# The value products of a head in two runs of four quads instead of six runs of one or two

## The chip, the cores and the metric

The kernel runs on one core of one Trainium2 chip. The metric is the device time of that core in microseconds (us). Three runs of the kernel before gave 2127.32, 2124.14 and 2127.29 us; their median is 2127.29 us. One further execution was profiled. It took 2123.39 us, and its span from the first to the last instruction is 2121.6 us. A difference is given as microseconds of the whole program unless it says "per head".

## The reference: four graph layers, the last one with attention

Four graph layers follow each other, each with a residual and a layer norm, on `x` (4096 x 128) and a dense 4096 x 4096 adjacency. The change touches only the last one, a masked attention with four heads of 32 channels:

```python
attn = jnp.einsum('nhc,mhc->hnm', q, k) / np.float32(np.sqrt(C))
mask = adj == 0.0
neg = jnp.where(mask[None], -jnp.inf, attn)
m = jnp.max(neg, axis=-1, keepdims=True)
e = jnp.where(mask[None], 0.0, jnp.exp(neg - m))
denom = jnp.sum(e, axis=-1, keepdims=True)
alpha = e / denom
out = jnp.einsum('hnm,mhc->hnc', alpha, v)
out = jnp.transpose(out, (1, 2, 0)).reshape(n, C * H)
x_r = x @ Ws + bs
beta = jax.nn.sigmoid(jnp.concatenate([out, x_r, out - x_r], axis=-1) @ Wb)
return beta * x_r + (1.0 - beta) * out
```

(The guards for rows without a neighbour are cut from the quotation.)

## The kernel before

The last stage works on 16 blocks of 256 rows of `n` (index `jj`), each with 4 heads (`h`) and each head with 2 tiles of 128 rows (`i`). So there are 128 steps `s` of one tile each, eight to a block, and 64 heads. A step with `i == 0` is called even here and one with `i == 1` odd. The order of each engine's work is written out by hand in the `step3` functions; semaphores alone connect the engines. In step `s` the engines work on three tiles at once: the scores of tile `s`, the exponentials of tile `s-1`, and the transposes of tiles `s-1` and `s-2`.

The work of one tile, and the short names that the text uses for it:

- **S0 to S3** (L773, TensorE): the scores against 1024 columns each, two matmuls of 512 columns into `pair[k % 2]`. `pair` has two buffers, so S2 waits until VectorE has read S0, and so on, across steps too.
- **m0 to m3** (L1463, VectorE): `masked` scales a quarter, adds the mask, writes it to `score[s % 2]` and keeps its maximum. Then `negmax` (L1513) makes the negative maximum of the row.
- **E0, E1** (L1019, ScalarE): the exponential of each half of the row, in place, in the next step.
- **T0 to T7** (L792, TensorE): the transposes of a quad, four blocks of 128 x 128, into one of three PSUM buffers. Quads 2 and 5, and quad 7 of an even tile, go to `turned[2]` and are copied by VectorE; the others go to `turned[0]` and `turned[1]` in turn and are copied by ScalarE (the table `take`). A transpose waits until the copy before it in its buffer is over: with two buffers on ScalarE's side, the second last copy; with one on VectorE's side, the last.
- **C0 to C7** (L1028 on ScalarE, L1471 on VectorE): the copies of the quads into `probt`.
- **V** (L809, TensorE): the value products of a head, for both its tiles together. A quad is four products, each with 32 columns of weights in its own quarter of the array, so that they run side by side. The profile counts two matmuls for each, eight for a quad.
- **N** (L818, TensorE) adds up the four quarters of a head after ScalarE has copied them to `headt` (L1040), and `att` (L1508, VectorE) divides by the sum of the exponentials (`dsum` L1491, reciprocal L1497).

TensorE's `step3` sets where the products stand. In an odd step they are quads 0 and 1, then 2, 3, and 4 and 5 of the current head, and in the following even step quad 6 and quad 7: six runs. ScalarE's `step3`, which the change leaves alone, goes in this order: E0 of tile `s-1`, in an even step `headt`, then C4, C6 (and C7 where it is ScalarE's) of tile `s-2`, then E1 of tile `s-1`, then C0, C1, C3 of tile `s-1`:

```python
if tile(jj, s - 2):
    out_of_psum(jj, s - 2, range(4, QUADS))
if tile(jj, s - 1):
    exps(jj, s - 1, 1)
    out_of_psum(jj, s - 1, range(4))
```

VectorE's `step3` has in one head of four, after step 3 of a block, the four dot products of the gate (L1521, L1524) ahead of the next tile's m0, and in another, after step 5, the block's last arithmetic (L1531 to L1544).

Of the kernel before, what the change touches and what calls it, by code (L numbers as in the profile page):

```python
# [42 lines left out]
HT = HW // P  # L43
# [50 lines left out]
def graph_layers(nc, a):  # L94
    ctx = ExitStack()
    with ctx:
# [245 lines left out]
        QUADS = NT // 4  # L342
# [12 lines left out]
        def tile(jj, s):  # L355

            return not isinstance(jj, int) or 0 <= STEPS * jj + s < STEPS * HC
# [8 lines left out]
        def counts(jj, tiles, quads):  # L366

            at = {}
            for s in tiles:
                for q in quads:  # L370
                    who, n = order(jj, s, q)
                    at[who] = n + 1
            return at
# [189 lines left out]
        def _(pe):  # L563
# [202 lines left out]
            def scores3(jj, h, i, k):  # L766
                s = STEPS * jj + HT * h + i
                if k == 0 and i == 0:
                    pe.wait_ge(q_in[h], 32 * (jj + 1))
                wait(pe, sc3_out, NQ * s + k - 1)  # L770
                for half_ in range(2):
                    m = slice(k * QW + half_ * CW, k * QW + (half_ + 1) * CW)
                    mm = pe.matmul(pair[k % 2][:, half_ * CW:(half_ + 1) * CW], qs[h][:, i * P:(i + 1) * P],  # L773
                                   keys[h][:, m], start=True, stop=True)
                mm.then_inc(sc3_mm, 1)
# [46 lines left out]
            def step3(jj, s):  # L822

                h, i = divmod(s, HT)

                def scores(k):
                    if tile(jj, s):
                        scores3(jj, h, i, k)

                def turns(lag, quads):
                    if tile(jj, s - lag):
                        turns3(jj, s - lag, quads)

                def products(lag, quads):
                    if tile(jj, HT * (h - lag)):
                        values(jj, h - lag, quads)

                scores(0)
                turns(2, (3,))  # L840
                if i == 1:
                    products(1, (0, 1))
                turns(2, (4,))
                if i == 0:
                    products(2, (6,))
                turns(2, (5,))
                scores(1)
                if i == 0:
                    products(2, (7,))
                if i == 1:  # L850
                    products(1, (2,))
                turns(2, (6,))
                scores(2)
                if i == 1:
                    products(1, (3,))
                turns(2, (7,))
                turns(1, (0,))
                scores(3)
                turns(1, (2,))
                if i == 0 and tile(jj, HT * (h - 2)):  # L860
                    head_natural(jj, h - 2)
                turns(1, (1,))
                if i == 1:
                    products(1, (4, 5))

            pe.wait_ge(pp_act, PPA * NC)
            pe.wait_ge(pp_dve, PPD * NC)
            for s in range(STEPS):
                step3(0, s)
# [307 lines left out]
        def _(dve):  # L1177
# [272 lines left out]
            def masked(jj, b, s, k):  # L1450
                h, i = divmod(s, HT)
                sg = STEPS * jj + s
                dve.wait_ge(sc3_mm, NQ * sg + k + 1)
                if h == 0:
                    dve.wait_ge(mask_done, HT * NQ * jj + NQ * i + k + 1)
                if not (isinstance(jj, int) and STEPS * jj + s < 2):
                    at = counts(jj, (s - 2,), (2 * k, 2 * k + 1))
                    if "act" in at:
                        dve.wait_ge(turn_a, at["act"])
                    if "dve" in at:  # L1460
                        dve.wait_ge(turn_d, at["dve"])
                m = slice(k * QW, (k + 1) * QW)
                dve.tensor_tensor_reduce(score[s % 2][:, m], pair[k % 2][:, :], masks[b][i][:, m], float(C) ** -0.5, -3.0e38,  # L1463
                                         ALU.add, ALU.max, qmax3[:, s % 2, k:k + 1]).then_inc(sc3_out, 1)
# [9 lines left out]
            def step3(jj, b, s):  # L1474
                h, i = divmod(s, HT)
                live = tile(jj, s)

                def out(lag, q):
                    if isinstance(jj, int) and (jj, s, lag) == (0, 1, 1):
                        projections_over(dve)  # L1480
                    if tile(jj, s - lag):
                        out_of_psum(jj, s - lag, q)

                group = i == 0 and tile(jj, HT * (h - 2))
                gg, hd = HEADS * jj + h - 2, (h - 2) % HEADS
                if live:
                    masked(jj, b, s, 0)
                out(2, 5)
                if group:
                    dve.wait_ge(exp3, 2 * HT * (gg + 1))  # L1490
                    dve.scalar_tensor_tensor(dsum[:, hd, :], den3[:, hd, 0, :], 1e-30, den3[:, hd, 1, :],  # L1491
                                             ALU.max, ALU.add).then_inc(dinv_chain, 1)
                if live:
                    masked(jj, b, s, 1)
                if group:
                    dve.wait_ge(dinv_chain, 2 * gg + 1)
                    dve.reciprocal(dinv[:, hd, :], dsum[:, hd, :]).then_inc(dinv_chain, 1)  # L1497
                out(2, 7)
                if live:
                    masked(jj, b, s, 2)  # L1500
                out(1, 2)
                if group:
                    dve.wait_ge(head_nat, gg + 1)
                    dve.wait_ge(dinv_chain, 2 * (gg + 1))
                    if hd == 0:
                        wait(dve, diff_pool, 2 * jj)
                    for i2 in range(HT):
                        dve.tensor_scalar(att_v[:, i2, :, hd], sums[:, C * i2:C * i2 + C],  # L1508
                                          dinv[:, hd, i2:i2 + 1], None, ALU.mult).then_inc(att_done, 1)
                if live:  # L1510
                    masked(jj, b, s, 3)
                    dve.wait_ge(sc3_out, NQ * (STEPS * jj + s + 1))
                    dve.tensor_reduce(negmax3[:, s % 2:s % 2 + 1], qmax3[:, s % 2, :], AX.X, ALU.max, negate=True)\  # L1513
                        .then_inc(max3, 1)
                if s == 3 and tile(jj, -1):

                    dve.wait_ge(att_done, HEADS * HT * jj)
                    dve.wait_ge(rest_loaded, 16 * jj)
                    for i2 in range(HT):
                        m = slice(i2 * D, (i2 + 1) * D)  # L1520
                        dve.tensor_tensor_reduce(dot_o[:, :], att[:, m], gate_out[:, :], 1.0, 0.0,  # L1521
                                                 ALU.mult, ALU.add, dots[:, 0, i2:i2 + 1]).then_inc(dots_done, 1)
                        dve.wait_ge(dots_done, 4 * (jj - 1) + 2 * i2 + 1)
                        dve.tensor_tensor_reduce(dot_o[:, :], rest_in[:, 0, m], gate_skip[:, :], 1.0, dots[:, 0, i2:i2 + 1],  # L1524
                                                 ALU.mult, ALU.add, dots[:, 1, i2:i2 + 1]).then_inc(dots_done, 1)
                        dve.wait_ge(dots_done, 4 * (jj - 1) + 2 * i2 + 2)
                if s == 5 and tile(jj, -1):

                    fin.round(jj - 1)
                    dve.wait_ge(gate_act, jj)  # L1530
                    fin.link(dve.tensor_scalar(dots[:, 3, :], dots[:, 2, :], 1.0, None, ALU.add))  # L1531
                    fin.link(dve.reciprocal(dots[:, 4, :], dots[:, 3, :]))
                    dve.wait_ge(diff_pool, 2 * jj)
                    wait(dve, rstd_pool[3], 4 * (jj - 1))
                    for i2 in range(HT):
                        m = slice(i2 * D, (i2 + 1) * D)
                        fin.add(dve.scalar_tensor_tensor(res3[:, m], diff[:, m], dots[:, 4, i2:i2 + 1], base[:, m],
                                                         ALU.mult, ALU.add))
                    fin.sync()
                    for i2 in range(HT):  # L1540
                        fin.add(dve.bn_stats(stats[:, i2, :], res3[:, i2 * P:(i2 + 1) * P]))
                    fin.sync()
                    for i2 in range(HT):
                        fin.add(dve.bn_aggr(mv[:, i2, :], stats[:, i2, :]))  # L1544
                    fin.done()
# [54 lines left out]
```

## Time and profile before

| what | value |
| --- | --- |
| median of three runs | 2127.29 us |
| profiled execution | 2123.39 us (span 2121.6 us) |
| TensorE matmul busy | 2062.3 us (97%) |
| VectorE busy | 1756.0 us (83%) |
| ScalarE busy | 1343.5 us (63%) |
| GpSimd busy | 699.6 us (33%) |
| mean granted TensorE clock | 0.991 |
| value products (L809), matmuls busy | 300.2 us, 4096 matmuls |

The busy time of matmuls is a union of spans whose ends are modelled: two spans can overlap, and a TensorE that is busy all the time is not at its peak. A row of the timeline gives the start of a stretch of like instructions, how long it lasts from its first start to its last end, the engine, the line, and in brackets the idle time of that engine just before, with who ended it. Because ends overlap, the working below goes from start to start. The last stage begins near 1037 us.

### The profile page before, as it was taken

Reading aid. Unit: us, or ns where it says so; the run is one execution under the profiler, and the core shown is the slowest. Engines: PE = TensorE matmul, PEld = TensorE weight load, DVE = VectorE, ACT = ScalarE, POOL = GpSimd, SP = SyncE. Lnnn points to the kernel's source line nnn. Section 1 sums busy time; section 2 is a strip of 40 time slices with the busy share of each in tenths; the row PEclk is TensorE's granted clock in tenths of the full one; section 3 lists DMA queues with packets and bytes.
Section 4 is the critical chain, followed back from the end, with each engine's and each line's share of the span. In section 5 each row is a group of like instructions: output and inputs, shape, how many; then the busy total and the mean of one; then the engine's idle time right before and its main releaser. Section 6 shows DMA issues by size and latency. Waiting matters only on the chain.

```text
span 2121.6 us, 36635 instructions
## 1 busy us (share of the span) xinstructions
PE 2062.3 (97%) x14080; PEld 1463.5 (69%) x14080; DVE 1756.0 (83%) x3583; ACT 1343.5 (63%) x1651; POOL 699.6 (33%) x384
## 2 busy tenths in 40 slices
PE   8999899979999999999899999999999999999997
PEld 3444588858888888887566666666666666666664
DVE  5998889967888888886788888888888888888885
ACT  0000277844444554552588888888888888888886
POOL 1333233220000000003544454544545446454421
PEclk9999999999999999999999999999999999999999
DMA  9888899957776777765522232222322223222200
GB/s 364 314 301 294 290 337 350 366 199 258 279 263 248 274 265 253 264 203 174 191 78 63 88 95 61 85 59 92 95 61 84 59 93 95 61 80 63 94 11 6
DMA packets 104621, 366.64 MB, mean 173 GB/s; under 512 B 9088, under 2 KB 31104, under 8 KB 100352
## 3 DMA queue, kind: packets, MB, share of 16 engines
q1 hardware_dynamic: 103680, 362.20, 49.4%
q8 instruction: 112, 1.84, 0.3%
q0 software_dynamic: 768, 2.10, 0.3%
q14 instruction: 61, 0.50, 0.1%
HBM read 353.78 MB, written 10.49 MB: 172 GB/s over the span
## 4 chain that ended last, share of the span: by engine, by line
PE 81%; DVE 10%; POOL 3%; ACT 2%; issue 2%; DMA 1%; SPq 1%; DVEq 0%; ACTq 0%; POOLq 0%
PE turned L792 21%; PE sums L809 11%; PE pair L773 11%; PE pair L608 10%; PE turned L671 5%; PE turned L680 5%; PE sums L680 5%; DVE low L1236 3%; PE pair L575 3%; PE pair L573 3%; PE pair L574 3%; DVE score L1463 2%; PE sums L818 1%; POOL rstd L1071 1%; POOL var_e L1069 1%
## 5 line engine op out<-in xcount | busy, mean ns | idle before, releaser
L792 PEld LDWEIGHTS turned<-ident,score 128*128 128x128 f32 x4096 | 458.6, 142 | 195.7 <-issue 105.7
L792 PE MATMUL turned<-ident,score 128*128 128x128 f32 x4096 | 588.6, 279 | 1.7 <-ACT probt L1028 1.6
L1019 ACT ACTIVATE score<-score,negmax 128x2048 f32<-128x2048 f32 x256 | 515.0, 2012 | 27.4 <-DVE negmax L1513 27.4
L1028 ACT COPY probt<-turned 128x512 f32<-128x512 f32 x704 | 396.0, 588 | 125.7 <-PE turned L792 122.7
L773 PE MATMUL pair<-keys,qs 128*128 128x512 f32 x1024 | 369.2, 442 | 5.5 <-DVE qmax L1463 3.1
L1471 DVE COPY probt<-turned 128x512 f32<-128x512 f32 x320 | 220.4, 689 | 133.1 <-PE turned L792 132.9
L1069 POOL TENSOR_SCALAR var_e<-mv 128x2 f32<-128x2 f32 (+1 forms) x48 | 40.1, 835 | 879.2 <-DVE mv L1405 460.9
L1463 DVE CUSTOM_DVE_ANT_0 score<-pair,mask 128x1024 f32<-128x1024 f32 x256 | 311.4, 1218 | 10.9 <-PE pair L773 7.8
L1463 DVE CUSTOM_DVE_ANT_0 score<-pair,xb 128x1024 f32<-128x1024 f32 x256 | 311.8, 1218 | 10.2 <-PE pair L773 8.7
L809 PE MATMUL sums<-probt,xa 128*32 128x256 f32 x4096 | 300.2, 388 | 0.0
L1126 POOL TENSOR_SCALAR mask<-rows 128x1024 bf16<-128x1024 f32 x64 | 233.2, 3644 | 99.6 <-DMA rows<-in_adj_rows 95.8
L1126 POOL TENSOR_SCALAR xb<-rows 128x1024 bf16<-128x1024 f32 x64 | 233.3, 3645 | 77.3 <-DMA rows<-in_adj_rows 73.2
L1360 DVE SCALAR_TENSOR_TENSOR mix<-cols,dis,turned 128x256 f32<-128x256 f32 x512 | 222.4, 477 | 38.2 <-PE turned L671 36.4
L608 PE MATMUL pair<-raw,xa 128*128 128x512 f32 x512 | 224.1, 599 | 8.3 <-DMA raw<-in_adj_cols 8.3
L1202 DVE CUSTOM_DVE_ANT_0 prob<-pair,rows,scal 128x1024 f32<-128x1024 f32 x128 | 164.0, 1283 | 52.6 <-PE pair L575 52.6
L963 ACT ACTIVATE prob<-prob,negmax 128x4096 f32<-128x4096 f32 x32 | 118.9, 3715 | 110.1 <-DVE negmax L1206 110.1
L608 PEld LDWEIGHTS pair<-raw,xa 128*128 128x128 f32 x512 | 97.6, 192 | 128.4 <-issue 120.1
L773 PEld LDWEIGHTS pair<-keys,qs 128*128 128x128 f32 x1024 | 154.7, 191 | 37.7 <-issue 26.9
L809 PEld LDWEIGHTS sums<-probt,xa 128*32 128x32 f32 x4096 | 93.9, 108 | 124.0 <-issue 101.5
L967 ACT ACTIVATE prob<-prob,nrm 128x4096 f32<-128x4096 f32 x32 | 118.9, 3716 | 66.6 <-DVE nrm L1373 66.6
L671 PE MATMUL turned<-ident,prob 128*128 128x128 f32 x1024 | 154.7, 274 | 2.5 <-ACT prob L967 2.0
L671 PEld LDWEIGHTS turned<-ident,prob 128*128 128x128 f32 x1024 | 127.8, 141 | 37.3 <-ACT prob L967 3.1
(139 smaller groups left out, 2737.2 us busy)
## 6 DMA issues: line engine op xcount, KB each, us to landing
raw<-in_adj_cols SPq DMA_DIRECT2D x128, 1024.0 KB, 5.2
rows<-in_adj_rows SPq DMA_DIRECT2D x32, 2048.0 KB, 7.5
cols<-in_adj_cols SPq DMA_DIRECT2D x128, 512.0 KB, 4.7
rows<-in_adj_rows SPq DMA_DIRECT2D x128, 512.0 KB, 4.6
qs<-q_dram SPq DMA_DIRECT2D x128, 64.0 KB
q_dram<-q_out SPq DMA_DIRECT2D x8, 512.0 KB, 4.8
rest_in<-rest_dram SPq DMA_DIRECT2D x16, 256.0 KB, 2.7
xa<-in_x SPq DMA_DIRECT2D x4, 512.0 KB, 10.8
```

What stands on the lines that cost most here:

```text
L608: mm = pe.matmul(o, xa[:, d], raw[:, slot(g), :, m, :], start=(t == 0), stop=(t == NT - 1))
L671: mm = pe.transpose(turned[slot][:, m * HW + i * P:m * HW + (i + 1) * P], prob[b][i][:, t * P:(t + 1) * P], ident[:, :])
L680: mm = pe.matmul(mix_sums[b][:, 0:HW], xa[:, t * D:(t + 1) * D], mix[(2 * v + s) % 4][:, m, :], start=(t == 0), stop=(t == NT - 1))
L773: mm = pe.matmul(pair[k % 2][:, half_ * CW:(half_ + 1) * CW], qs[h][:, i * P:(i + 1) * P], keys[h][:, m], start=True, stop=True)
L792: mm = pe.transpose(turned[slot][:, m * P:(m + 1) * P], score[s % 2][:, t * P:(t + 1) * P], ident[:, :])
L809: mm = pe.matmul(sums[C * m:C * m + C, 0:HW], xa[:, t * D + C * h:t * D + C * h + C], probt[:, t, :], start=(q == 0), stop=(q == QUADS - 1))
L1019: act.activation(score[s % 2][:, m], score[s % 2][:, m], ACT.Exp, bias=negmax3[:, s % 2:s % 2 + 1], accum_out=den3[:, h, half_, i:i + 1]). ...
L1028: act.copy(probt[:, 4 * q:4 * q + 4, i * P:(i + 1) * P], turned[take[s % STEPS, q][1] % 2][:, :].rearrange("p (m n) -> p m n", m=4))\
L1126: pool.tensor_scalar(masks[b][i][:, k * QW:(k + 1) * QW], rows3[k % 2][:, :], 0.0, MASKED, ALU.is_equal, ALU.mult).then_inc(mask_done, 1)
L1360: ins = dve.scalar_tensor_tensor(mix[(2 * v + s) % 4][:, m, :], cols2[v % 4][:, 2 * s + m, :], dis[:, t:t + 1], turned[slot][:, m * HW:(m ...
L1463: dve.tensor_tensor_reduce(score[s % 2][:, m], pair[k % 2][:, :], masks[b][i][:, m], float(C) ** -0.5, -3.0e38, ALU.add, ALU.max, qmax3[:, ...
L1471: dve.tensor_copy(probt[:, 4 * q:4 * q + 4, i * P:(i + 1) * P], turned[2][:, :].rearrange("p (m n) -> p m n", m=4)).then_inc(ev_d, 1)
```

## The change

In TensorE's `step3` the six runs become two. Quads 4 to 7 of the head before are one run in the even step, between T3 and S1. Quads 0 to 3 of the current head are one run in the odd step, behind S1. T6 and T7 now follow each other directly behind S2, with T0 of the next tile behind them, and nothing stands behind T1 at the end of the odd step. On VectorE the copy C5 moves from before m1 to behind it, and C7 from before m2 to behind it. The number of instructions is the same on every engine.

```diff
+                natural = i == 0 and tile(jj, HT * (h - 2))
                 scores(0)
                 turns(2, (3,))
-                if i == 1:
-                    products(1, (0, 1))
-                turns(2, (4,))
                 if i == 0:
-                    products(2, (6,))
+                    products(2, range(4, QUADS))
+                    scores(1)
+                    turns(2, (4,))
+                else:
+                    turns(2, (4,))
+                    scores(1)
+                    products(1, range(4))
                 turns(2, (5,))
-                scores(1)
-                if i == 0:
-                    products(2, (7,))
-                if i == 1:
-                    products(1, (2,))
-                turns(2, (6,))
                 scores(2)
-                if i == 1:
-                    products(1, (3,))
-                turns(2, (7,))
+                turns(2, (6, 7))
                 turns(1, (0,))
                 scores(3)
                 turns(1, (2,))
-                if i == 0 and tile(jj, HT * (h - 2)):
+                if natural:
                     head_natural(jj, h - 2)
                 turns(1, (1,))
-                if i == 1:
-                    products(1, (4, 5))
...
                 if live:
                     masked(jj, b, s, 0)
-                out(2, 5)
                 if group:
                     dve.wait_ge(exp3, 2 * HT * (gg + 1))
                     dve.scalar_tensor_tensor(dsum[:, hd, :], den3[:, hd, 0, :], 1e-30, den3[:, hd, 1, :],
...
                     dve.wait_ge(dinv_chain, 2 * gg + 1)
                     dve.reciprocal(dinv[:, hd, :], dsum[:, hd, :]).then_inc(dinv_chain, 1)
-                out(2, 7)
+                out(2, 5)
                 if live:
                     masked(jj, b, s, 2)
+                out(2, 7)
                 out(1, 2)
```

TensorE from S0 of an even step on, before (`pair` rows are scores, `turned` rows transposes, `sums` rows value products; here S0, T3, T4, quad 6, T5, S1, quad 7, T6, S2):

```order
L773 MATMUL pair0<-keys0,qs0 128x512 x2
L792 MATMUL turned1<-ident,score0 128x128 x4
L792 MATMUL turned0<-ident,score0 128x128 x4
L809 MATMUL sums<-probt,xa 32x256 x4
L792 MATMUL turned2<-ident,score0 128x128 x4
L773 MATMUL pair1<-keys0,qs0 128x512 x2
L809 MATMUL sums<-probt,xa 32x256 x4
L792 MATMUL turned1<-ident,score0 128x128 x4
L773 MATMUL pair0<-keys0,qs0 128x512 x2
```

The same stretch after the change (S0, T3, quads 4 to 7, S1, T4, T5, S2, T6):

```order
L773 MATMUL pair0<-keys1,qs1 128x512 x2
L792 MATMUL turned0<-ident,score0 128x128 x4
L809 MATMUL sums<-probt,xa 32x256 x16
L773 MATMUL pair1<-keys1,qs1 128x512 x2
L792 MATMUL turned1<-ident,score0 128x128 x4
L792 MATMUL turned2<-ident,score0 128x128 x4
L773 MATMUL pair0<-keys1,qs1 128x512 x2
L792 MATMUL turned0<-ident,score0 128x128 x4
```

Here S1 has moved behind all four quads, and T4, T5 behind S1.

TensorE at the end of an odd step before, from S2 over quad 3, T7, T0, S3, T2, T1 and quads 4 and 5 to S0 and T3 of the next step:

```order
L773 MATMUL pair0<-keys0,qs0 128x512 x2
L809 MATMUL sums<-probt,xa 32x256 x4
L792 MATMUL turned1<-ident,score1 128x128 x4
L792 MATMUL turned0<-ident,score0 128x128 x4
L773 MATMUL pair1<-keys0,qs0 128x512 x2
L792 MATMUL turned2<-ident,score0 128x128 x4
L792 MATMUL turned1<-ident,score0 128x128 x4
L809 MATMUL sums<-probt,xa 32x256 x8
L773 MATMUL pair0<-keys1,qs1 128x512 x2
L792 MATMUL turned0<-ident,score0 128x128 x4
```

And after, from S2 over T6, T7, T0, S3, T2, T1 to S0 and T3:

```order
L773 MATMUL pair0<-keys1,qs1 128x512 x2
L792 MATMUL turned1<-ident,score1 128x128 x4
L792 MATMUL turned0<-ident,score1 128x128 x4
L792 MATMUL turned1<-ident,score0 128x128 x4
L773 MATMUL pair1<-keys1,qs1 128x512 x2
L792 MATMUL turned2<-ident,score0 128x128 x4
L792 MATMUL turned0<-ident,score0 128x128 x4
L773 MATMUL pair0<-keys2,qs2 128x512 x2
L792 MATMUL turned1<-ident,score0 128x128 x4
```

T6 has moved behind S2, so that T6, T7 and T0 use ScalarE's two buffers three times in a row, and the run of quads 4 and 5 is gone from between T1 and S0.

VectorE in an even step before (m0, C5, `dsum`, m1, reciprocal, C7, m2, C2):

```order
L1463 ISA score0,qmax3<-pair0,xb 128x1024
L1463 ISA qmax3 128x1
L1471 COPY probt<-turned2 128x4x128
L1491 SCALAR_TENSOR_TENSOR dsum<-den3 128x2
L1463 ISA score0,qmax3<-pair1,xb 128x1024
L1463 ISA qmax3 128x1
L1497 RECIPROCAL dinv<-dsum 128x2
L1471 COPY probt<-turned2 128x4x128
L1463 ISA score0,qmax3<-pair0,xb 128x1024
L1463 ISA qmax3 128x1
L1471 COPY probt<-turned2 128x4x128
```

And after (m0, `dsum`, m1, reciprocal, C5, m2, C7 and C2, `att`, m3; the lines are six lower now):

```order
L1457 ISA score0,qmax3<-pair0,xb 128x1024
L1457 ISA qmax3 128x1
L1484 SCALAR_TENSOR_TENSOR dsum<-den3 128x2
L1457 ISA score0,qmax3<-pair1,xb 128x1024
L1457 ISA qmax3 128x1
L1490 RECIPROCAL dinv<-dsum 128x2
L1465 COPY probt<-turned2 128x4x128
L1457 ISA score0,qmax3<-pair0,xb 128x1024
L1457 ISA qmax3 128x1
L1465 COPY probt<-turned2 128x4x128 x2
L1502 TENSOR_SCALAR att<-sums,dinv 128x32 x2
L1457 ISA score0,qmax3<-pair1,xb 128x1024
```

C5 and C7 now each stand one quarter later, and both behind a quarter that waits for its scores.

## Rows read from the trace of the kernel before

**Rows 1.** Busy time by stretch: us, then each engine's busy us (instructions), clock, DMA.

```profile
1160.00:2100.00 940.00, 938.22 (x8378) 630.72 (x8377) 800.14 (x1747) 805.93 (x1147) 447.42 (x203) 1.00 0.24 73
```

**Rows 2.** Groups of that stretch: count | busy us, mean ns | idle before.

```profile
L809 PE MATMUL sums<-probt,xa 128*32 128x256 f32 x3624 | 266.0, 388 | 0.0
```

**Rows 3.** Timeline, TensorE, end of an even step into the odd one.

```profile
1601.69 0.73 PE L773 MATMUL pair<-keys,qs 128*128 128x512 f32 x2
1602.36 0.66 PE L792 MATMUL turned<-ident,score 128*128 128x128 f32 x4
...
1603.61 0.71 PE L773 MATMUL pair<-keys,qs 128*128 128x512 f32 x2
1604.16 0.60 PE L792 MATMUL turned<-ident,score 128*128 128x128 f32 x4
1604.69 1.07 PE L809 MATMUL sums<-probt,xa 128*32 128x256 f32 x16
1605.69 1.09 PE L792 MATMUL turned<-ident,score 128*128 128x128 f32 x8
1606.54 0.71 PE L773 MATMUL pair<-keys,qs 128*128 128x512 f32 x2
1607.18 0.64 PE L809 MATMUL sums<-probt,xa 128*32 128x256 f32 x8
1607.75 0.66 PE L792 MATMUL turned<-ident,score 128*128 128x128 f32 x4
1608.16 0.71 PE L773 MATMUL pair<-keys,qs 128*128 128x512 f32 x2
```

**Rows 4.** Timeline, VectorE, the same stretch.

```profile
1600.41 1.22 DVE L1463 CUSTOM_DVE_ANT_0 score<-pair,mask 128x1024 f32<-128x1024 f32 x1
...
1601.63 0.67 DVE L1471 COPY probt<-turned 128x512 f32<-128x512 f32 x1
...
1603.36 0.68 DVE L1471 COPY probt<-turned 128x512 f32<-128x512 f32 x1
...
1604.28 1.21 DVE L1463 CUSTOM_DVE_ANT_0 score<-pair,mask 128x1024 f32<-128x1024 f32 x1
...
1608.91 1.23 DVE L1463 CUSTOM_DVE_ANT_0 score<-pair,mask 128x1024 f32<-128x1024 f32 x1 [0.26 <-PE pair L773]
```

**Rows 5.** Timeline, all engines, end of that odd step.

```profile
1609.38 1.09 PE L792 MATMUL turned<-ident,score 128*128 128x128 f32 x8
...
1610.07 0.59 ACT L1028 COPY probt<-turned 128x512 f32<-128x512 f32 x1 [1.04 <-PE turned L792]
...
1610.55 2.01 ACT L1019 ACTIVATE score<-score,negmax 128x2048 f32<-128x2048 f32 x1
1610.77 1.04 PE L792 MATMUL turned<-ident,score 128*128 128x128 f32 x8
...
1611.41 0.69 DVE L1471 COPY probt<-turned 128x512 f32<-128x512 f32 x1 [1.26 <-PE turned L792]
...
1612.55 1.07 ACT L1028 COPY probt<-turned 128x512 f32<-128x512 f32 x2
...
1613.32 1.07 PE L792 MATMUL turned<-ident,score 128*128 128x128 f32 x8
```

**Rows 6.** Timeline, the program's last steps, where the order thins out.

```profile
2100.93 1.08 ACT L1028 COPY probt<-turned 128x512 f32<-128x512 f32 x2
...
2101.58 0.66 PE L792 MATMUL turned<-ident,score 128*128 128x128 f32 x4 [0.79 <-ACT probt L1028]
...
2106.50 1.93 PE L809 MATMUL sums<-probt,xa 128*32 128x256 f32 x32
```

**Rows 7.** Timeline, VectorE, a step with the gate's dot products: negmax, next m0.

```profile
1596.37 0.16 DVE L1513 TENSOR_REDUCE negmax<-qmax 128x1 f32<-128x5 f32 x1
...
1598.60 1.22 DVE L1463 CUSTOM_DVE_ANT_0 score<-pair,mask 128x1024 f32<-128x1024 f32 x1
```

## The prediction, made before the changed kernel was run

> **What bounds the kernel now.** I read the stretches first. In 940 us of the last stage TensorE's matmuls are busy 938 us at a clock of 1.00; VectorE is busy 800 and ScalarE 806 us [rows 1]. The groups of the same stretch count 3624 value matmuls [rows 2]; a head has 64, so this is 56.6 heads, 16.60 us for one. Then the timeline, start to start. TensorE goes from one stretch to the next without a pause beyond its own overheads; the other two wait for it (1.04 us before one copy, 1.26 before another [rows 5]). So TensorE's own list of work sets the pace today, and the reader would expect that fewer stops on it give time back. But ScalarE and VectorE are at 86% and 85%, each in a fixed order, and TensorE's transposes wait for copies. What matters is how long the longest closed circle of such waits is in the new order, against 16.60.
>
> **What the change removes.** Going into and out of a run of value products costs something beyond the products. Two further quads lengthen a run by 1.93 - 1.07 = 0.86 us [rows 6, 3], 0.43 each. A run of one takes 0.57 from its start to the next start, a run of two 1.00 [rows 3]: 0.14 over. S to a run is 0.64 where S to a transpose is 0.55, T4 to a run 0.53 [rows 3], another 0.09. So at least 0.23 us for each run, and four fewer per head: 0.92 us per head, 59 us over 64 heads, if nothing else came late. The new run of four takes 1.00 + 0.86 = 1.86 to the next start.
>
> **What it adds: two waits that the old order covered.** Taken from the same rows, one term for each step from cause to effect:
>
> - a score stretch to the quarter m on VectorE that reads it: 0.75 (1608.16 to 1608.91 [rows 3, 4])
> - m1 with the reciprocal to the copy behind it: 1.22 (1600.41 to 1601.63); a copy with the next quarter to the following copy: 1.73 (1601.63 to 1603.36); C2 with `att` to m3: 0.92 (1603.36 to 1604.28) [rows 4]
> - a quarter to the scores that reuse its buffer: 1.28 (1600.41 to 1601.69 [rows 4, 3])
> - VectorE's copy to the transpose that reuses its buffer: 0.73 (1601.63 to 1602.36 [rows 4, 3])
> - a transpose to its copy: 0.64 (1610.77 to 1611.41 [rows 5])
> - on ScalarE a copy to the next instruction: 0.48, an exponential to the next copy: 2.00 (1610.07, 1610.55, 1612.55 [rows 5]); a copy to the transpose that reuses its buffer: 0.65 (2100.93 to 2101.58, where the transpose is shown waiting for it [rows 6])
> - TensorE without waiting: S to T 0.55, T to a run 0.53, S to a run 0.64, T behind a run to S 0.41, T to T 0.85 - 0.41 = 0.44 [rows 3].
>
> ScalarE's arm. C7 of an odd tile, then E1, then C0 are one fixed order on ScalarE, and T3 of the next even step reuses C0's buffer. Before, T7 began at 1609.38, C0 at 1612.55, so T3 could start at 1613.20, and TensorE came to it at 1613.32 [rows 5]: 0.12 us of slack, held open by quads 4 and 5 and by T7 being early. In the new order TensorE needs from T6 to that T3 only 2 x 0.44 + 0.41 + 0.55 + 0.44 + 0.41 + 0.55 = 3.24 us, while ScalarE needs 0.64 + 0.48 + 0.48 + 2.00 + 0.65 = 4.25. TensorE waits about 1.0 us, part of it already at T0, which is the third transpose in a row on two buffers. Behind the waiting T3 stand the run of four and S1, and for S1 waits VectorE.
>
> VectorE's arm. In the even step S1 now comes 1.86 us later, and both copies stand behind m1. T7 (an even tile's quad 7 shares VectorE's one buffer with C5) waits for C5, T2 for C7, and m3 stands behind C2, which needs T2. S1 of the odd step needs m3. From the even S1 to the odd S1 this takes 0.75 + 1.22 + 1.73 + 0.73 + 0.64 + 0.92 + 1.28 = 7.27 us. TensorE's own work there is 6.3 to 6.4 (S1, T4, T5, S2, T6, T7, T0, S3, T2, N, T1, S0, T3, T4, with 1.25 from T2 over N and T1 to S0 [rows 3]): about 0.9 us of waiting in three places. What was idle cover before (C5 ran while S1 was computed) is gone.
>
> **The circle.** Both arms lie on one circle, T3 to the next even step's T3:
> T3 to run 0.53, run to S1 1.86, to m1 0.75, to C5 1.22, over m2 to C7 1.73, to T2 0.73, to C2 0.64, over `att` to m3 0.92, to the odd S1 1.28, to the second run 0.64, run to T5 1.86, to S2 0.41, to T6 0.55, to C6 0.64, to C7 0.48, to E1 0.48, to C0 2.00, to T3 0.65. Sum: **17.37 us per head**.
>
> Other waits, followed through the same order with S0 of the even step at 0 and T3 at 1.2, have room: the even m0 ends near 3.05 and m1 starts at 4.35; E0 of the odd step ends near 13.1 and C6 needs ScalarE at 15.0; the last quads of either run are copied some 0.3 us ahead. The DMAs for masks and queries only get more time.
>
> **The closing parts.** In one head of four the gate's dot products put 2.23 us between negmax and the next m0 [rows 7], some 2.1 more than otherwise. The 1.3 us of room ahead of m1 take in part of it, 0.8 stays, and m1 is on the circle. The other closing part is shorter and has no row here; I put it at 0.3. Together 1.1 per four heads, 0.28 per head. The average is then 17.37 + 0.28 = 17.65, against 16.60: **+1.05 us per head**.
>
> **The sum.** The first and last head do not have the full pattern, so 63 heads: +66 us. On the profiled execution's 2123.4 us this gives 2189.6, say **2190 us**, +3.1%. The median of the runs shown is 3.9 us above the profiled execution; I leave the sum on the latter. The circle has eighteen terms, most of them from places where the later one is seen waiting or directly behind. The least sure are the 0.65 (one place), the 0.64 for ScalarE (read on VectorE) and the closing parts. An error of 0.15 to 0.25 us per head is 10 to 16 us, and the forecast's own range is 2174 to 2206.
>
> The extra wait has no row of its own before, so its bounds: from below, no wait is left and only the stops count, 0.92 less per head (2064 us); from above, the closing parts find no room, and the dot products' full 2.1 us and the other's 0.3 fall on the circle: 2.4 per four heads, 0.6 per head instead of 0.28, 2210 us. I take the circle, since each of its terms is a row.
>
> **Rivals.**
>
> *Only the stops count* (faster, 2064 us). This is what the rule of the skill and a TensorE at 99.8% say. It decides if ScalarE and VectorE can run ahead far enough. Against it: they can't run ahead, with two buffers and one, and ScalarE's slack at T3 was 0.12 us. 4%.
>
> *Only ScalarE's arm holds* (a little faster, about 2113 us). If the copies C5 and C7 did not delay T7 and T2, the circle would lose 0.9 to 1.0 us and be near 16.4, 0.15 under today's average with the closing parts. For it: VectorE has 15% idle. Against it: that idle time stands ahead of m1 now, where it helps nobody. 5%.
>
> *Only VectorE's arm holds* (slower by less, about 2146 us). Without the 1.0 us at T3 and T0 an ordinary head would take 16.36, but then the closing parts no longer find room ahead of m1 and cost about 0.6 per head: 16.95, +0.35. It would be so if C0 came earlier than E1 allows; I see no way for that. 9%.
>
> *No difference*: gains and waits cancel within 0.2%, about what a measurement here can tell from no change. 2%.
>
> **How the numbers follow.** The circle 80%, the rivals 4, 5, 9 and 2%. Faster by over 0.2% is 0.09, within 0.2% 0.02, slower 0.89. The range is 2160 to 2212: the forecast's own range, widened for a circle with a few terms wrong, and it leaves out the rivals.
>
> **What would show it.** Right: TensorE's busy time in the last stage falls from 99.8% to about 90%; before a transpose T3 of the even step an idle time of 0.7 with ScalarE's copy named; before T0 of the odd step 0.3 to 0.5 with a copy of ScalarE; before T7 and T2 of the even step 0.3 to 0.4 each with VectorE's copy; before S1 of the odd step 0.2 with VectorE's maximum; a head every 17.4 us and 18.2 with the dot products; two runs per head of 1.93 us. The start until 1037 us unchanged. Wrong: a TensorE still busy throughout with heads every 15.5 us, or an even-step T3 that waits for nothing, or a pause that is long somewhere that this circle does not pass.

## The result: 3.3% slower, and the profile after

| | before | after |
| --- | --- | --- |
| median | 2125.72 us (4 runs, 2124.13 to 2127.32) | 2194.33 us (4 runs, 2193.38 to 2199.14) |
| profiled execution | 2123.39 us | 2193.38 us |
| value matmuls (L809) busy | 300.2 us | 247.6 us |
| a head, mean over 1160 to 2100 us | 16.60 us | 17.74 us |
| an ordinary head (without a closing part), one run of quads 0, 1, ... to the next | 16.52 us | 17.54 us (17.51 to 17.55) |

The ratio is 1.0327, with a 95% interval of 1.0308 to 1.0346. The prediction was 2190 us, range 2160 to 2212, slower with 0.89. Ratios here and below leave out slow executions: there was one, 7932.79 us, of the kernel before, next to e8, e9 and e10.

The stretches of after, with the columns of [rows 1]. In the first 1037 us TensorE is busy within 2 us of what it was (the first line here is of the kernel before). The same 940 us of the last stage now hold a TensorE that is idle 72 us of them.

```profile
0.00:1037.00 1037.00, 996.64 (x4608) 748.15 (x4608) 846.02 (x1599) 432.21 (x355) 185.60 (x152) 0.99 0.78 277
...
0.00:1037.00 1037.00, 998.33 (x4608) 749.83 (x4608) 845.25 (x1597) 432.35 (x355) 184.12 (x152) 0.99 0.78 277
...
1160.00:2100.00 940.00, 868.33 (x7851) 619.58 (x7851) 748.79 (x1640) 756.29 (x1074) 447.61 (x198) 1.00 0.24 72
```

The groups of that stretch, as in [rows 2]. 3392 value matmuls against 3624 are 53.0 heads, 17.74 us each; the products themselves got cheaper (60 ns of busy time for one instead of 73). The transposes are where TensorE now sits idle:

```profile
L792 PE MATMUL turned<-ident,score 128*128 128x128 f32 x3399 | 484.2, 277 | 71.8 <-ACT probt L1022 39.9 <-DVE probt L1465 32.0
...
L809 PE MATMUL sums<-probt,xa 128*32 128x256 f32 x3392 | 205.0, 382 | 0.0
```

The chain of work that ended last, from the page of the profile, names the same thing. Here are its shares by engine for after; TensorE's was 81%, VectorE's 10%, ScalarE's 2% before:

```profile
PE 64%; DVE 18%; ACT 10%; issue 4%; POOL 2%; DMA 1%; SPq 1%; DVEq 0%; ACTq 0%; POOLq 0%
```

The timeline of one head of after, all engines, from the odd step's run to the even step's S1.

```profile
1608.17 1.93 PE L809 MATMUL sums<-probt,xa 128*32 128x256 f32 x32
...
1610.04 0.66 PE L792 MATMUL turned<-ident,score 128*128 128x128 f32 x4
...
1610.45 0.71 PE L773 MATMUL pair<-keys,qs 128*128 128x512 f32 x2
...
1611.00 1.04 PE L792 MATMUL turned<-ident,score 128*128 128x128 f32 x8
...
1611.64 1.07 ACT L1022 COPY probt<-turned 128x512 f32<-128x512 f32 x2 [1.39 <-PE turned L792]
...
1612.37 0.63 PE L792 MATMUL turned<-ident,score 128*128 128x128 f32 x4 [0.33 <-ACT probt L1022]
1612.59 2.02 ACT L1013 ACTIVATE score<-score,negmax 128x2048 f32<-128x2048 f32 x1
...
1614.09 0.72 PE L773 MATMUL pair<-keys,qs 128*128 128x512 f32 x2
...
1614.59 1.07 ACT L1022 COPY probt<-turned 128x512 f32<-128x512 f32 x2
...
1615.23 0.66 PE L792 MATMUL turned<-ident,score 128*128 128x128 f32 x4 [0.42 <-ACT probt L1022]
...
1615.82 1.93 PE L809 MATMUL sums<-probt,xa 128*32 128x256 f32 x32
...
1617.68 0.73 PE L773 MATMUL pair<-keys,qs 128*128 128x512 f32 x2
...
1618.45 1.22 DVE L1457 CUSTOM_DVE_ANT_0 score<-pair,mask 128x1024 f32<-128x1024 f32 x1 [1.22 <-PE pair L773]
...
1619.67 0.67 DVE L1465 COPY probt<-turned 128x512 f32<-128x512 f32 x1
...
1620.40 1.09 PE L792 MATMUL turned<-ident,score 128*128 128x128 f32 x8 [0.21 <-DVE probt L1465]
```

The reader sees ScalarE's arm here. T6 and T7 start at 1611.00, C6 and C7 at 1611.64, T0 waits for C6 until 1612.37. E1 starts at 1612.59, C0 at 1614.59, and T3, which TensorE could have started 0.55 after S0, at 1614.64, starts at 1615.23. Behind it the run of four delays S1 to 1617.68; VectorE has then been idle 1.22 us and starts m1 at 1618.45; C5 starts at 1619.67, and T7 waits for it until 1620.40. The next odd run starts at 1625.71, 17.54 us after the first. In [rows 5] the same T3 came 0.12 us after it could.

### The profile page after: what moved, and what is told of

Its sections match the earlier page's. It is cut to its first block, busy times and chain, and to the rows that moved or that the text cites. A ratio compares the mean times of both kernels' runs of the same rounds, so it can differ in the third digit from the quotient of the medians.

```text
span 2191.6 us, 36635 instructions
## 1 busy us (share of the span) xinstructions
PE 2050.3 (94%) x14080; PEld 1499.5 (68%) x14080; DVE 1751.3 (80%) x3583; ACT 1345.4 (61%) x1651; POOL 696.2 (32%) x384
## 4 chain that ended last, share of the span: by engine, by line
PE 64%; DVE 18%; ACT 10%; issue 4%; POOL 2%; DMA 1%; SPq 1%; DVEq 0%; ACTq 0%; POOLq 0%
PE turned L792 12%; PE pair L608 10%; PE sums L809 9%; PE pair L773 7%; DVE score L1457 6%; PE turned L671 5%; PE turned L680 5%; PE sums L680 5%; ACT score L1013 4%; ACT probt L1022 4%; DVE probt L1465 4%; DVE low L1230 3%; PE pair L575 3%; PE pair L573 3%; PE pair L574 2%
## 5 line engine op out<-in xcount | busy, mean ns | idle before, releaser
L792 PEld LDWEIGHTS turned<-ident,score 128*128 128x128 f32 x4096 | 465.1, 142 | 244.4 <-DVE probt L1465 80.6
L809 PE MATMUL sums<-probt,xa 128*32 128x256 f32 x4096 | 247.6, 382 | 0.0
L809 PEld LDWEIGHTS sums<-probt,xa 128*32 128x32 f32 x4096 | 120.0, 109 | 99.8 <-issue 23.3
```

The lines of the kernel that those rows point to most:

```text
L792: mm = pe.transpose(turned[slot][:, m * P:(m + 1) * P], score[s % 2][:, t * P:(t + 1) * P], ident[:, :])
L809: mm = pe.matmul(sums[C * m:C * m + C, 0:HW], xa[:, t * D + C * h:t * D + C * h + C], probt[:, t, :], start=(q == 0), stop=(q == QUADS - 1))
```

## The experiments

All times are medians; ratios are against executions of the kernel before on the same chip. "Runs of products" counts those of one head. "Head" is the spacing of the runs of products in the timeline. "Extra" is what the two heads with a closing part of VectorE (the dot products; the last arithmetic) take beyond it.

| kernel | runs of products | median, us | ratio (95%) | ordinary head | extra |
| --- | --- | --- | --- | --- | --- |
| before | 6 | 2126 | 1 | 16.52 | 0.39, 0 |
| after | 2 | 2194.3 | 1.0327 (1.0308 to 1.0346) | 17.54 | 0.45, 0.34 |
| e1, TensorE's part | 2 | 2188.4 | 1.0287 (1.0269 to 1.0305) | 17.63 | 0.08, 0 |
| e2, VectorE's part | 6 | 2186.6 | 1.0285 (1.0265 to 1.0306) | 17.38 | 0.62, 0.23 |
| e3, even run ahead of T3 | 2 | 2178.3 | 1.0242 (1.0225 to 1.0258) | 17.08 | 0.87, 0.78 |
| e4, four runs | 4 | 2097.0 | 0.9859 (0.9843 to 0.9875) | 15.93 | 0.83, 0.25 |
| e5, copy on the circle | 2 | 2208.4 | 1.0389 (1.0373 to 1.0404) | 17.94 | 0.1, 0 |
| e6, copy beside it | 2 | 2194.8 | 1.0325 (1.0308 to 1.0342) | 17.54 | 0.45, 0.32 |
| e7, copy in before | 6 | 2146.3 | 1.0096 (1.0081 to 1.0111) | 16.93 | 0, 0 |
| e8, four runs, closing early | 4 | 2083.9 | 0.9802 (0.9787 to 0.9818) | 15.93 | 0, 0 |
| e9, after, closing early | 2 | 2181.5 | 1.0265 (1.0249 to 1.0281) | 17.53 | 0, 0 |
| e10, three runs | 3 | 2121.2 | 0.9979 (0.9970 to 0.9989) | 16.31 | 0.83, 0.24 |

### One part of the change alone (e1, e2)

e1 has the new `step3` of TensorE and the old one of VectorE:

```diff
                 if live:
                     masked(jj, b, s, 0)
+                out(2, 5)
...
-                out(2, 5)
+                out(2, 7)
                 if live:
                     masked(jj, b, s, 2)
-                out(2, 7)
                 out(1, 2)
```

> TensorE's order of after with VectorE's order of before (C5 ahead of m1, C7 ahead of m2). Theory circle: the order of TensorE alone closes it. C5 now comes ahead of m1, but waits for T5, which stands behind the run and S1; from even S1 to odd S1 I work out 7.43 us against 7.36 in after, ScalarE's arm unchanged: a head near 17.6 us, 2195 to 2202 us. Rival 'VectorE's new order is what costs': the even step's waits of T7 and T2 vanish and the time falls by 0.6 us or more per head, to 2155 or less. Rival 'only the stops count': about 2064.

Measured: 2188.4 us, an ordinary head 17.63 us as worked out (17.6). The time is 6.6 us below the expectation's band, because the closing parts cost next to nothing here. The rival that VectorE's order is what costs falls: with the old order the slowdown is nearly whole. The waits of TensorE (1160 to 2080 us: total us, times, longest) show the copies C5 and C7 no longer as what holds the matmuls up, and the scores waiting for VectorE's quarters instead:

```profile
PE turned L792 <- ACT probt L1022: 39.1, 104, 0.4
...
PE pair L773 <- DVE qmax L1457: 18.5, 65, 0.3
```

e2 has the old TensorE and the new VectorE:

> TensorE's order of before (six runs) with VectorE's order of after (C5 behind m1, C7 behind m2). Theory circle: even S1 to T2 over m1, C5, m2, C7 takes 0.75 + 1.22 + 1.73 + 0.74 = 4.44 us, TensorE's own way there 3.54, so 0.9 us per head: about 2182 us, T7 waiting 0.5 and T2 0.4, no wait at T3 or T0. Rival 'the two edits add up': what e1 lacks of the whole slowdown, near 0 if e1 shows all of it.

Measured: 2186.6 us, an ordinary head 17.38 against 17.44 worked out. TensorE's timeline of e2 in the even step of a head with the block's last arithmetic in it: S2, T7 with T0, S3, and T2, both T7 and T2 waiting for a copy of VectorE. In an ordinary head T7 starts 0.52 us later than TensorE could and T2 0.34, where 0.5 and 0.4 were expected.

```profile
1582.46 0.72 PE L773 MATMUL pair<-keys,qs 128*128 128x512 f32 x2
1583.75 1.09 PE L792 MATMUL turned<-ident,score 128*128 128x128 f32 x8 [0.57 <-DVE probt L1471]
1584.60 0.72 PE L773 MATMUL pair<-keys,qs 128*128 128x512 f32 x2
1585.49 0.66 PE L792 MATMUL turned<-ident,score 128*128 128x128 f32 x4 [0.18 <-DVE probt L1471]
```

So each half of the change alone costs about 60 us, and both together 68: they don't add up. Each of the three orders has a longest circle of its own: 17.63 us in e1, 17.38 in e2, 17.54 in after. Undoing either half would have given back a tenth of the loss. Next to TensorE's new order the moved copies even shorten an ordinary head by 0.09 us; they cost time only because the closing parts then take 0.20 us per head instead of 0.02.

### The wait at T3 covered (e3)

```diff
                 scores(0)
-                turns(2, (3,))
                 if i == 0:
                     products(2, range(4, QUADS))
+                turns(2, (3,))
+                if i == 0:
                     scores(1)
```

> After with one move: in the even step the run of four stands ahead of T3 instead of behind it. Theory circle: T3's wait for C0 (0.6 us) lies under the run; the circle then goes over C6 and T0: 16.9 us per ordinary head against 17.54, about 2155 us, T3 waits for nothing, T0 still 0.33. Rival 'TensorE's idle time is not on one circle, another wait takes its place': 2185 or more. Rival 'only the stops count': no change from after, 2194.

Measured: 2178.3 us, between the two. The wait at T3 is gone and 0.46 us per ordinary head with it, where 0.64 were expected. The timeline of e3's even step shows the wait that came in its place: T3 itself is later now, so C3, E0, `headt` and C4 of ScalarE are later, and T0 of the even step waits 0.40 us where in after it waited for nothing.

```profile
1608.19 0.59 ACT L1023 COPY probt<-turned 128x512 f32<-128x512 f32 x1 [1.64 <-PE turned L792]
...
1608.67 2.01 ACT L1014 ACTIVATE score<-score,negmax 128x2048 f32<-128x2048 f32 x1
...
1610.67 0.36 ACT L1035 COPY headt<-sums 128x256 f32<-128x256 f32 x1
...
1610.92 1.08 ACT L1023 COPY probt<-turned 128x512 f32<-128x512 f32 x2
...
1611.66 0.63 PE L792 MATMUL turned<-ident,score 128*128 128x128 f32 x4 [0.40 <-ACT probt L1023]
```

The rest of the miss is in the closing parts, which cost 0.41 us per head on average here, where I had kept the 0.2 of after.

### Time added on the circle and beside it (e5, e6, e7)

One extra copy of ScalarE, into a tile that nobody reads. In e5 and e7 it stands ahead of E1 of the odd step, in e6 behind E0 and ahead of C4:

```diff
                 if tile(jj, s - 1):
+                    if i == 1:
+                        act.copy(junk[:, :], gate_w[:, :])
                     exps(jj, s - 1, 1)
```

> After with one extra ScalarE copy in each odd step, 128 x 384 from and to SBUF into a tile nobody reads, directly ahead of E1: on the circle. I estimate 0.35 to 0.45 us for it. Theory circle: the whole of it is added to each head, +0.4 x 64 = +25 us, about 2219, and T3's wait grows by as much. Rival 'ScalarE has 20% idle time that takes it': 2194.

> After with the same extra copy in the odd step, but ahead of C4, behind E0: beside the circle, where ScalarE then waits 1.4 us for T6. Theory circle: no change, 2192 to 2197. Rival 'ScalarE's amount of work is what costs': the same as the run with the copy ahead of E1, about 2219.

> The kernel before with the extra copy ahead of E1 in the odd step. Theory: T3 had 0.12 us of slack behind C0, so 0.4 - 0.12 = 0.28 us per head appear, about +17 us, 2143. Rival 'before, TensorE's own list sets the pace with room to spare': 2126.

Measured: e5 +14 us against after, e6 +0.5, e7 +20.6 against before. In e5's timeline the copy takes 0.42 us of ScalarE's row (1604.84 to 1605.26) and T3 waits 0.84 instead of 0.42:

```profile
1604.84 0.53 ACT L1040 COPY junk<-gate_w 128x384 f32<-128x384 f32 x1
...
1605.26 2.02 ACT L1014 ACTIVATE score<-score,negmax 128x2048 f32<-128x2048 f32 x1
...
1607.89 0.66 PE L793 MATMUL turned<-ident,score 128*128 128x128 f32 x4 [0.84 <-ACT probt L1023]
```

An ordinary head takes 17.94 us, 0.40 more: the copy goes into the time almost whole. That the median rises by only 14 us and not 25 is because the closing parts cost nothing any more in e5: with T3 later, m1 is later, and m0 has room. The same copy in e6, ahead of the 1.39 us that ScalarE waits for T6 in after, changes neither the head nor the median. It is the place on ScalarE that counts, not the amount of its work. In e7 a head takes 16.93, 0.41 more, where 0.28 was expected. Its timeline shows why. T3 starts 0.85 us behind S0 instead of 0.58, so 0.27 of the copy's 0.42 us come through there. T3 and T4 start at 1557.71 and the run behind them at 1558.84, 1.13 us instead of 1.00: T4 itself comes 0.58 behind T3 instead of 0.44, which fits a wait for C1, as T3 waits for C0.

```profile
1554.67 0.52 ACT L1046 COPY junk<-gate_w 128x384 f32<-128x384 f32 x1
...
1557.08 1.06 ACT L1029 COPY probt<-turned 128x512 f32<-128x512 f32 x2
...
1557.71 1.20 PE L793 MATMUL turned<-ident,score 128*128 128x128 f32 x8
...
1558.84 0.64 PE L810 MATMUL sums<-probt,xa 128*32 128x256 f32 x8
```

The kernel before was thus within 0.15 us of this circle at T3 (0.12 had been worked out), and closer still at T4, though the rows of its TensorE showed no idle time at all.

### Fewer stops where the arms stay open (e4, e10)

e4 is the kernel before with quads 6 and 7 in one run, and quads 2 and 3 in one run:

```diff
-                if i == 0:
-                    products(2, (6,))
                 turns(2, (5,))
                 scores(1)
                 if i == 0:
-                    products(2, (7,))
-                if i == 1:
-                    products(1, (2,))
+                    products(2, (6, 7))
                 turns(2, (6,))
                 scores(2)
                 if i == 1:
-                    products(1, (3,))
+                    products(1, (2, 3))
```

> The kernel before with quads 6 and 7 in one run behind S1 of the even step, and quads 2 and 3 in one run behind S2 of the odd step: four runs of two instead of six. T7 to the next T3, and VectorE's order, stay. Theory: both stops saved count, 0.3 us each as the chain of before has them, and ScalarE's arms just fit: 16.0 us per ordinary head, somewhat more lost to the closing parts, about 2097 us (2088 to 2108). Rival 'the circle through ScalarE already binds before': 2120 or more.

Measured: 2097.0 us, ratio 0.9859, an ordinary head 15.93. Two stops fewer gave 16.52 - 15.93 = 0.59 us, so a stop costs **0.30 us** here. TensorE is busy in e4 too for 916 of the 920 us from 1160 to 2080, so no new wait hides in this figure. T7, quads 4 and 5, S0 and T3 stand as before, and so does VectorE's order. The premise of the change, that stops cost, is right, and the gain is there as long as nothing moves that a buffer waits for.

e10 goes one stop further on top of e4:

```diff
-                if i == 1:
-                    products(1, (0, 1))
                 turns(2, (4,))
...
                 if i == 1:
-                    products(1, (2, 3))
+                    products(1, range(4))
```

> Four runs of two with quads 0 to 3 of the odd step in one run behind S2: three runs. Worked from the timeline of before: without products ahead of it the odd S1 waits 0.2 us for m3 and S2 0.4 for m0; from T3 to T7 it takes 5.3 us against 5.0 with four runs. Theory circle: 0.3 us per head slower than four runs although one stop less, about 2115 us (2108 to 2122). Rival 'each stop saved counts': 2097 - 19 = 2078.

Measured: 2121.2 us, 24 slower than e4 with one stop fewer. The ordinary head is 16.31 (16.2 worked out). TensorE's timeline of e10 in the odd step shows a score held up by VectorE where it had products to do before:

```profile
1588.31 1.55 PE L792 MATMUL turned<-ident,score 128*128 128x128 f32 x12
1589.71 0.73 PE L773 MATMUL pair<-keys,qs 128*128 128x512 f32 x2
1590.28 0.60 PE L792 MATMUL turned<-ident,score 128*128 128x128 f32 x4
1591.09 0.73 PE L773 MATMUL pair<-keys,qs 128*128 128x512 f32 x2 [0.22 <-DVE qmax L1457]
1591.76 1.93 PE L809 MATMUL sums<-probt,xa 128*32 128x256 f32 x32
```

### The closing parts by themselves (e8, e9)

The closing parts move within their step to ahead of C2, where VectorE waits in every odd step:

```diff
                 out(2, 7)
                 if live:
                     masked(jj, b, s, 2)
+                if s == 3 and tile(jj, -1):
...
+                if s == 5 and tile(jj, -1):
...
                 out(1, 2)
```

(Shown on e8, which is e4 with this move; e9 is after with it. The moved blocks are the four dot products and the block's last arithmetic, which stood behind `negmax`.)

> Four runs of two, and VectorE's two closing parts moved within their odd step from behind negmax to ahead of C2 of the next tile, where VectorE waits 1.26 us for T2 in every odd step. With four runs the heads with a closing part take 16.76 and 16.19 us against 15.93 otherwise. Theory: the closing parts stand in front of m0 on the way to the next scores, and in the idle 1.26 us at most 0.8 of the longer one is left, which the even step's 0.8 us ahead of C5 covers: all heads near 15.95, about 2081 us (2078 to 2087). Rival 'VectorE's total work is what costs in those heads': 2097 as with four runs.

> After with the same move of the closing parts. Theory: in the changed kernel they cost 0.45 and 0.34 us in two of four heads, because m0 then ends behind the time at which m1 could start; moved ahead of C2 they lie in an idle time of 1.4 us: 0.2 us per head back, about 2182 us. Rival 'C2 comes later and with it m3': C2 and m3 of the odd step are not on the circle, but if they were, 2194 or more.

Measured: e8 2083.9 us, e9 2181.5 us. In e9 the runs of the odd steps are now all 17.53 us apart, with a closing part or without:

```profile
1541.60 1.93 PE L809 MATMUL sums<-probt,xa 128*32 128x256 f32 x32
...
1559.13 1.93 PE L809 MATMUL sums<-probt,xa 128*32 128x256 f32 x32
...
1576.65 0.64 PE L809 MATMUL sums<-probt,xa 128*32 128x256 f32 x8
```

So the closing parts made up 12.8 us of after (2194.3 - 2181.5), and the circle of 17.53 the rest. In e8 all heads but the last take 15.92 to 15.94. e8 beats both kernels: 2.0% faster than before (ratio 0.9802, interval 0.9787 to 0.9818).

## Why the prediction was right, step by step, and where steps missed

- **The circle.** Predicted 17.37 us for an ordinary head, measured 17.54. It runs where it was drawn, and its length was under-sized by 0.17. Its terms in the timeline of after: T3 to the run 0.59, to S1 1.86, to m1 0.77, to C5 1.22, over m2 to C7 1.73, to T2 0.74, to C2 0.70, to m3 0.92, to the odd S1 1.28, to the run 0.66, to T5 1.87, to S2 0.41, to T6 0.55, to C6 0.64, over C7 to E1 0.95, to C0 2.00, to T3 0.64. The sum is 17.53. Most of the difference stands behind a wait: T3, which has waited, is followed by the run after 0.59 instead of 0.53, and T2 by its own copy after 0.70 instead of 0.64. The two least sure terms, 0.65 and 0.64, came out as 0.64 and 0.64. e5 and e6 show the circle: the same copy counts with 0.40 of its 0.42 us on it and not at all beside it.
- **ScalarE's arm.** Predicted 1.0 us, measured from start to start 0.50 at T0 and 0.59 at T3. e7 shows the slack before: 0.15 us at T3, where 0.12 had been worked out.
- **VectorE's arm.** Predicted 0.9 in three places, measured from start to start 0.37 at T7, 0.34 at T2, 0.31 at the odd S1. e2 shows that VectorE's part alone would have cost the same 0.9 us. This the prediction didn't say: it treated both arms as one effect, and e1 and e2 show that either edit alone loses nine tenths of the time.
- **What a stop costs.** This step missed: 0.23 us per run, worked out from neighbouring rows, was too small. e4 shows 0.30. The 0.23 left out that a stretch of eight transposes behind a run takes 0.85 to the next start where it takes 0.79 behind scores. The forecast didn't rest on it, since the circle sets the time; with 0.30 the rival "only the stops count" would have stood at an estimated 2047 and not at 2064 us.
- **The closing parts.** Mis-sized too: 0.28 us per head was predicted, 0.20 measured (0.45 and 0.34 in two of four heads; e9 gives the same, 12.8 us). The dot products' term was the one too large, 0.45 for the predicted 0.8: they put only 1.91 us between negmax and m0 this time, against 2.23 in [rows 7], since the longest of the four took 0.61 us instead of 1.00. The other part's 0.3 came out as 0.34.
- **The sum.** +0.17 in the circle and -0.08 in the closing parts give 0.09 per head, some 6 us. In the profiled executions the first run of products began 2.7 us later (1059.14 against 1056.45), 0.8 of which lies ahead of the stage. From the first run to the last, 67.3 us were added, less than the 72 that 63 heads at 1.14 us would be, since the first and last heads, where the order is thin, add less. With the later start this is 70.0 us, against 66 predicted.
- **What would show it.** TensorE's busy time fell to 92.4% and not to about 90%. The idle times that the profile names are shorter than predicted (0.33 at T0, 0.42 at T3, 0.21 at T7, 0.18 at T2), and at the odd S1, where 0.2 was predicted, it names none: the row's idle time begins at the modelled end of the stretch before, 0.16 to 0.17 us after the time at which the next could have started. From start to start T0, T7 and T2 are as predicted or just above (0.50, 0.37, 0.34), T3 is 0.59 where 0.7 was predicted, and the odd S1 0.31. A head with the dot products takes 17.99 us and not 18.2.

## What to carry to other kernels

An engine that is busy all the time can be within 0.15 us per head of another bound, as here. Before work of such an engine is gathered into longer runs, follow each buffer's circle (produce, copy, reuse) through the new order and compare the longest with the present period: the pieces that are gathered were often what covered a wait. Fewer stops pay (0.30 us each here) if the pieces that hold the buffers' reuse apart stay where they are. And side work such as the closing parts belongs into an engine's regular wait, not in front of the instruction that the others need next.

## What the runs showed that was not expected

Of the four dot products at the end of a block, one takes much longer than its like, in every kernel but e9, and not always the same one. In e8's timeline, VectorE and GpSimd:

```profile
1510.38 3.63 POOL L1122 TENSOR_SCALAR mask<-rows 128x1024 bf16<-128x1024 f32 x1
...
1510.42 1.14 DVE L1503 CUSTOM_DVE_ANT_0 dot_o<-att,gate_out 128x128 f32<-128x128 f32 x1
...
1511.61 0.35 DVE L1506 CUSTOM_DVE_ANT_0 dot_o<-rest_in,gate_skip,dots 128x128 f32<-128x128 f32 x1
...
1512.00 0.29 DVE L1503 CUSTOM_DVE_ANT_0 dot_o<-att,gate_out 128x128 f32<-128x128 f32 x1
```

1.14 us against 0.29 for the same operation on the other half; in after 0.61 against 0.29, in the kernel before 1.00 against 0.35 for the other one. The profile doesn't name what holds it up, but the traces show what it keeps time with: in 14 of the 16 blocks of e8 and of after, the long one ends 1.18 to 1.19 us behind the start of one of GpSimd's conversions (`mask<-rows` or `xb<-rows`; here 1510.38 to 1511.56). In the kernel before it is 1.18 to 1.34. In e9 the dot products start 0.85 us behind such a start, the first ends at the same 1.18 us, and it takes only 0.34:

```profile
1554.94 3.63 POOL L1120 TENSOR_SCALAR mask<-rows 128x1024 bf16<-128x1024 f32 x1
...
1555.79 0.34 DVE L1501 CUSTOM_DVE_ANT_0 dot_o<-att,gate_out 128x128 f32<-128x128 f32 x1
```

So the dot product seems to be held by the first part of GpSimd's instruction. No run here moved or removed GpSimd's work, so that this is the cause, and by what means, stays open.
